# First norm of the attention taken from the mixer's transposed rows, one scatter chunk a slot, and two attention slots placed inside the last mixer slots

### Which function is being tuned?

```python
mod = (_silu(L0_c) @ L0_wmod).reshape(L0_c.shape[0], 6, 1, -1)
h = _layernorm(x, axis=-1) * (1 + ca) + sa
x = x + ga * _L0_attn_ref(h, ...)          # Mamba-2: h + mixer(h)
h = _layernorm(x, axis=-1) * (1 + cb) + sb
x = x + gb * _L0_ffn_ref(h, ...)           # top 2 of 8 experts, comb * keep
mod = (_silu(L1_c) @ L1_wmod).reshape(L1_c.shape[0], 6, 1, -1)
h = _layernorm(x, axis=-1) * (1 + ca) + sa
x = x + ga * _L1_attn_ref(h, ...)          # softmax attention, one head of 128
h = _layernorm(x, axis=-1) * (1 + cb) + sb
x = x + gb * _L1_ffn_ref(h, ...)           # top 2 of 8 experts, F = 512, layer norm
```

### What was edited?

- `h_next`, a new SBUF tensor, holds the first norm's rows of layer 1, transposed, for all sequences. In the mixer, ScalarE writes it with a second eviction of bank 6 right behind that of `h_all`, with the scale and shift of layer 1; `s_aev` is raised behind both. Query, key and value read `h_next`; the query of sequence s waits for `s_aev` (`next_ready`).
- Removed from the attention: the first norm's statistics, power, shift, four normed chunks, four transposes and `h3`. In the path that is not taken, they are computed in a block of their own.
- `groups`: four groups of 4 chunks, then eight of 2.
- Scatters: `scatters_at` gives each chunk a slot, one a slot for groups of 4 and one each 0.75 slot for groups of 2, never ahead of slot e + 5. Two chunks fall into slots 23, 26, 30, 32, 34 and 36; one into each other slot from 8 to 29, none into 31, 33 and 35.
- The power of the second norm stands at the end of slot e, behind that slot's scatters.
- Attention slots -2 and -1 run inside mixer slots 34 and 35, through `between`, ahead of the last steps of those slots (on ScalarE ahead of the evictions of bank 6).
- ScalarE computes one exponential of a single column in slot m = -9.

```diff
@@ mixer: gpsimd, scalar, vector and tensor bodies @@
-            def body(s, b, c):
+            def body(s, b, c, between=None):
...
@@ mixer, scalar body, ahead of "if s in turned" @@
+                if between:
+                    between()
...
@@ mixer, scalar body @@
                         ins = ac.activation(h_all[:, tb, at:at + P], bank[6][:, 3 * P:4 * P], ACT.Identity,
                                             scale=mod[:, 0, 4, tb:tb + 1], bias=mod[:, 0, 3, tb:tb + 1])
+                        ins = ac.activation(k.h_next[:, tb, at:at + P], bank[6][:, 3 * P:4 * P], ACT.Identity,
+                                            scale=mod[:, 1, 1, tb:tb + 1], bias=mod[:, 1, 0, tb:tb + 1])
                     ins.then_inc(S["s_aev"], 1)
...
@@ mixer, vector and tensor bodies, ahead of 'if ("out", s) in seventh' @@
+                if between:
+                    between()
...
+        k.next_ready = [turned[NC * b + NC - 1 + 4] + 1 for b in range(NB)]
...
@@ layer1 @@
-        groups = [(s, 0, NC) for s in range(5)] + [(s, c, 2) for s in range(5, NB) for c in (0, 2)]
+        groups = [(s, 0, NC) for s in range(4)] + [(s, c, 2) for s in range(4, NB) for c in (0, 2)]
...
+        scatters_at, at = {}, 0.0
+        for q, (s, c0, n) in enumerate(groups):
+            for j in range(n):
+                at = max(at + (1.0 if n == NC else 0.75), end_of[q] + 5)
+                scatters_at.setdefault(int(at), []).append((q, j))
...
             for s in k.mixer_slots:
-                mixer_body(s, s // NC, s % NC)
-                for m in beside.get(s, ()):
-                    body(m, m // NC, m % NC, True)
+                def attention():
+                    for m in beside.get(s, ()):
+                        body(m, m // NC, m % NC, True)
+                if s < NT + 2:
+                    mixer_body(s, s // NC, s % NC)
+                    attention()
+                else:
+                    mixer_body(s, s // NC, s % NC, attention)
...
@@ layer1, gpsimd body @@
-                if m - 1 in ends_at:
-                    q = ends_at[m - 1]
+                for q, j in scatters_at.get(m, ()):
+                    if chunk(m):
+                        wait(pool, "x_new", m)
+                    scatter(q, j)
+                if m in ends_at:
+                    q = ends_at[m]
                     n = groups[q][2]
                     wait(pool, "b_ve", q + 1)
                     wait(pool, "b_xn", q)
                     g.tensor_tensor(rs_b[:, 0:n], ve_b[:, 0:n], k.half_neg[:, 0:n], ALU.pow).then_inc(S["b_rs"], 1)
-                if c == 3 and seq(b + 3):
-                    s = b + 3
-                    wait(pool, "a_ve", s + 1)
-                    wait(pool, "a_nm", s)
-                    wait(pool, "a_xn", s)
-                    g.tensor_tensor(rs_a[:], ve_a[:], k.half_neg[:], ALU.pow).then_inc(S["a_rs"], 1)
-                for j in range(NC):
-                    if m - 5 - j in ends_at and j < groups[ends_at[m - 5 - j]][2]:
-                        if chunk(m):
-                            wait(pool, "x_new", m)
-                        scatter(ends_at[m - 5 - j], j)
...
@@ layer1, scalar body: the first exponential, and what goes @@
+                    ac.activation(eexp[:, 0:1], ones[:, 0:1], ACT.Exp)
...
-                    for i in range(NC):
-                        ins = ac.activation(xn_a[:, i, :], x[:, s * NC + i, :], ACT.Identity, scale=rs_a[:, i:i + 1], bias=nm_a[:, i:i + 1])
-                    ins.then_inc(S["a_xn"], 1)
...
-                    ac.activation(h3[:, s % 2, :], bank_of(("h3", s))[:], ACT.Identity, scale=mod[:, 1, 1, s:s + 1], bias=mod[:, 1, 0, s:s + 1]).then_inc(S["u_act"], 1)
...
@@ layer1, vector body @@
-                    v.scalar_tensor_tensor(out=nm_a[:], in0=mv_a[:].rearrange("p c t -> p (c t)")[:, 0::2], scalar=-1.0, in1=rs_a[:],
-                                           op0=ALU.mult, op1=ALU.mult).then_inc(S["a_nm"], 1)
...
-                    for i in range(NC):
-                        v.bn_stats(st_a[:, i, :], x[:, s * NC + i, :]).then_inc(S["a_stats"], 1)
...
@@ layer1, tensor body @@
-            def query(s):
+            def query(s, first):
                 bank_free(pe, ("q", s))
-                read(pe, ("h3", s))
-                t_.matmul(bank_of(("q", s))[:], wq, h3[:, s % 2, :], start=True, stop=True).then_inc(S["u_mm"], 1)
+                if first:
+                    wait(pe, "s_aev", k.next_ready[s])
+                t_.matmul(bank_of(("q", s))[:], wq, h_next[:, s, :], start=True, stop=True).then_inc(S["u_mm"], 1)
...
-                if c == 1 and seq(b + 2):
-                    turned(b + 2)
```

More of the change, by code:

```diff
@@ L300, in body, with body_then @@
                     g_.tensor_tensor(rs1[:], ve1[:], half_neg[:], ALU.pow).then_inc(S["l1_rs"], 1)
[L302 removed]
+            def body_then(s, b, c, between=None):
+                body(s, b, c)
+                if between:
+                    between()
+            return body_then
         def scalar_program(act):
@@ L1233, in _ @@
                 kept["gpsimd"](pool)
+                for s in range(NB):
+                    wait(pool, "n_ve", s + 1)
+                    wait(pool, "n_xn", s)
+                    g.tensor_tensor(rs_a[:], ve_a[:], k.half_neg[:], ALU.pow).then_inc(S["n_rs"], 1)
                 before = again(body)
@@ L1336, in _ @@
                 kept["scalar"](act)
+                for s in range(NB):
+                    wait(act, "n_t", s + 1)
+                    ac.activation(h_next[:, s, :], bank[0][:], ACT.Identity, scale=mod[:, 1, 1, s:s + 1], bias=mod[:, 1, 0, s:s + 1]).then_inc(S["n_h"], 1)
                 before = again(body)
@@ L1474, in body @@
                     v.tensor_scalar(ve_b[:, 0:n], mv_b[:, s % 2, c0:c0 + n].rearrange("p c t -> p (c t)")[:, 1::2], EPS, None, ALU.add).then_inc(S["b_ve"], 1)
-                if c == 3 and seq(b + 3):
-                    s = b + 3
-                    wait(dve, "a_mv", NC * s)
-                    for i in range(NC):
-                        v.bn_stats(st_a[:, i, :], x[:, s * NC + i, :]).then_inc(S["a_stats"], 1)
-                    wait(dve, "a_stats", NC * (s + 1))
-                    wait(dve, "a_nm", s)
-                    for i in range(NC):
-                        v.bn_aggr(mv_a[:, i, :], st_a[:, i, :]).then_inc(S["a_mv"], 1)
-                    wait(dve, "a_mv", NC * (s + 1))
-                    wait(dve, "a_rs", s)
-                    v.tensor_scalar(ve_a[:], mv_a[:].rearrange("p c t -> p (c t)")[:, 1::2], EPS, None, ALU.add).then_inc(S["a_ve"], 1)
                 if m - 1 in ends_at:
@@ L1557, in _ @@
                 kept["vector"](dve)
+                for s in range(NB):
+                    wait(dve, "n_mv", NC * s)
+                    for i in range(NC):
+                        v.bn_stats(st_a[:, i, :], x[:, s * NC + i, :]).then_inc(S["n_stats"], 1)
+                    wait(dve, "n_stats", NC * (s + 1))
+                    wait(dve, "n_xn", s)
+                    for i in range(NC):
+                        v.bn_aggr(mv_a[:, i, :], st_a[:, i, :]).then_inc(S["n_mv"], 1)
+                    wait(dve, "n_mv", NC * (s + 1))
+                    v.tensor_scalar(ve_a[:], mv_a[:].rearrange("p c t -> p (c t)")[:, 1::2], EPS, None, ALU.add).then_inc(S["n_ve"], 1)
+                    wait(dve, "n_rs", s + 1)
+                    wait(dve, "n_t", s)
+                    for i in range(NC):
+                        ins = v.tensor_scalar(xn_a[:, i, :], x[:, s * NC + i, :], mv_a[:, i, 0:1], rs_a[:, i:i + 1], ALU.subtract, ALU.mult)
+                    ins.then_inc(S["n_xn"], 1)
                 n_step[0] = 0
@@ L1745, in body @@
                     value(b + 1)
-                if c == 1 and seq(b + 2):
-                    turned(b + 2)
                 if c == 2 and seq(b + 2):
-                    query(b + 2)
+                    query(b + 2, first)
                 if c == 3 and seq(b + 2):
@@ L1771, in _ @@
                 kept["tensor"](pe)
+                for s in range(NB):
+                    wait(pe, "n_xn", s + 1)
+                    wait(pe, "n_h", s)
+                    for i in range(NC):
+                        mm = nc.tensor.transpose(bank[0][:, i * P:i * P + P], xn_a[:, i, :], ident[:])
+                    mm.then_inc(S["n_t"], 1)
+                wait(pe, "n_h", NB)
                 before = again(body)
```

39 lines of the change are left out of this document (10 added, 29 removed).

### Where does the old version spend its time?

How to read it: one execution, slowest core, us unless ns; L and a number is a source line. 1 busy time by engine, 2 the same in 40 slices (tenths; PEclk the granted TensorE clock), 3 DMA queues, 4 the chain that set the end, 5 groups by cost and what they waited for, 6 DMA issues and landing times.

```text
span 660.2 us, 13896 instructions
## 1 busy us (share of the span) xinstructions
PE 558.9 (85%) x3533; PEld 464.5 (70%) x3533; DVE 435.1 (66%) x1646; ACT 355.3 (54%) x975; POOL 273.4 (41%) x326
## 2 busy tenths in 40 slices
PE   5789998989999999878699898876299999999593
PEld 3567777777777778766377666755299999999441
DVE  3534758585858575667488767867466666666257
ACT  4657373838384737243566566543056656656224
POOL 2211323232324141422012545777456666666333
PEclk9779999999999999879799999997599999999887
DMA  8499999990000000000171001111222222222383
GB/s 285 133 224 171 162 168 175 161 191 27 1 17 0 17 1 17 1 16 1 38 221 64 29 30 33 40 47 50 58 59 70 68 72 67 72 71 68 91 214 106
DMA packets 76003, 55.05 MB, mean 83 GB/s; under 512 B 10520, under 2 KB 68888, under 8 KB 75664
## 3 DMA queue, kind: packets, MB, share of 16 engines
q1 hardware_dynamic: 70352, 43.39, 34.7%
q0 software_dynamic: 4320, 8.99, 4.1%
q10 hardware_dynamic: 1248, 1.71, 0.7%
HBM read 40.88 MB, written 31.58 MB: 110 GB/s over the span
## 4 chain that ended last, share of the span: by engine, by line
PE 50%; issue 19%; DVE 16%; POOL 7%; DMA 4%; ACT 3%; ACTq 0%; DVEq 0%; POOLq 0%; SPq 0%
PE bank L1792 10%; PE bank L1810 10%; PE bank L634 3%; POOL queue L1200 3%; PE bank L636 3%; PE bank L736 3%; PE bank L635 3%; PE bank L1667 2%; PE bank L1683 2%; PE bank L733 2%; DMA arena<-in_conv_w 1%; PE bank L1783 1%; PE bank L728 1%; PE bank L1648 1%; PE bank L1673 1%
## 5 line engine op out<-in xcount | busy, mean ns | idle before, releaser
L1243 POOL DMA_INDIRECT results<-arena x71 | 75.9, 1070 | 55.6 <-ACT arena L1352 51.2
L280 POOL TENSOR_TENSOR arena<-arena,half_neg 128x1 f32<-128x1 f32 x32 | 17.5, 547 | 193.2 <-ACT arena L407 193.2
L1792 PE MATMUL bank<-front,arena 128*128 128x128 f32 x568 | 78.0, 281 | 1.2 <-issue 0.6
L1810 PE MATMUL bank<-h_all,front 128*128 x568 | 76.8, 279 | 0.1
L1792 PEld LDWEIGHTS bank<-front,arena 128*128 128x128 f32 x568 | 70.6, 196 | 3.9 <-issue 3.1
L1200 POOL DMA_INDIRECT queue<-arena,pos x64 | 63.2, 988 | 20.3 <-issue 14.4
L634 PE MATMUL bank<-h_hi,wc_hi 128*128 128x512 f32 x128 | 59.8, 467 | 13.5 <-ACT arena L401 12.2
L1810 PEld LDWEIGHTS bank<-h_all,front 128*128 128x128 f32 x568 | 69.9, 194 | 0.4 <-issue 0.3
L1574 DVE COPY arena<-arena 128x516 f32 x71 | 35.9, 506 | 43.4 <-PE bank L1792 34.8
L401 ACT ACTIVATE arena<-bank,arena 128x512 f32<-128x512 f32 x32 | 22.0, 687 | 59.8 <-PE bank L636 59.7
L635 PE MATMUL bank<-h_hi,wc_lo 128*128 128x512 f32 x128 | 52.8, 412 | 0.0
(11 more groups left out here) (272 smaller groups left out, 1471.6 us busy)
## 6 DMA issues: line engine op xcount, KB each, us to landing
queue<-in_pad_rows SPq DMA_DIRECT2D x8, 2178.0 KB, 35.3
arena<-queue SPq DMA_DIRECT2D x71, 66.0 KB, 1.9
rows<-mod_rows SPq DMA_DIRECT2D x8, 384.0 KB, 6.2
x_keep<-x SPq DMA_DIRECT2D x8, 256.0 KB, 2.0
arena<-in_w SPq DMA_DIRECT2D x1, 2048.0 KB, 9.1
h_all<-in_w SPq DMA_DIRECT2D x1, 2048.0 KB, 7.9
h_all<-results SPq DMA_DIRECT2D x8, 256.0 KB, 4.8
arena<-results SPq DMA_DIRECT2D x8, 256.0 KB, 5.3
```

The lines of the kernel that those rows point to most:

```text
L1243: pool.indirect_dma_start(k.results, bass.IndirectOffsetOnAxis(ap=xg[:, c, D:D + 1].bitcast(I32), axis=0), yw[:, c, :], None).then_inc(S[f ...
L1792: mm = t_.matmul(bank[(2 if g < NG // 2 else 6) + p][:, g * P:g * P + P], wc[:, p, g * P:g * P + P], xt[:, p, :], start=True, stop=True)
L1810: mm = t_.matmul(bank[4 + p][:, 0:D], ht[:, p, g * P:g * P + P], w2[:, e, g, :], start=(g == 0), stop=(g == NG - 1))
```

### How fast was the old version?

| | |
|---|---|
| median of 3 runs | 661.21 us (659.46 to 667.43) |
| the profiled execution | 662.07 us, its span 660.2 us |
| busy: PE, DVE, ACT, POOL | 558.9, 435.1, 355.3, 273.4 us |
| mean granted clock of PE | 0.937 of 2.4 GHz |

### What was predicted before the run?

No single engine was taken to bind the span; GpSimd was said to set the attention's end. From 662.07 us, -4.4 - 1.3 - 8.4 - 2.5 - 5.0 = -21.6 gave 640.5 us, range 635 to 649.

### Did it help?

Run time went down by 3.2%.

The changed kernel takes **642.04 us** (median of 10 runs, 640.64 to 643.28), the kernel before 662.9 us (median of 10 runs beside it). The ratio is 0.9683, with a 95% interval of 0.9656 to 0.9709. The forecast was 640.5 us, from 635 to 649. The profiled execution took 640.27 us with a span of 638.5 us, 21.7 us shorter than the span before.

The account below looks back on a forecast made before the run.

Parts of the forecast that it names:

- The four terms of the attention: Attention stretches between x updates, T(m) being chunk m's: -1.3 to T(4), -8.4 to T(16), -2.5 to T(20), -5.0 after.
- the end of the mixer: Last mixer slots up to chunk 0's transposes: first norm's work and waits go, -4.4 us, bounds -1 and -6.
- The term -1.28 for the table load: End of the mixer: the exponential's table load moves to slot 28, where ScalarE has nothing due, -1.28 us.
- Two slots inside: Mixer slots 34 and 35: running two attention slots inside them gives -0.4 us, between +1 and -1.
- The two evictions in the last slots: Last three mixer slots: nothing covers ScalarE's added eviction there, +1.0 us.
- The rival that the mixer's end gives little: End of the mixer: evictions behind attention work cost what the norm gave, -1 instead of -4.4, 643.9 us; chance 0.10.
- both holes of a sequence: T(4) to T(16): TensorE's two holes a sequence, waits for each norm's rows, both go; 13.6 us a sequence, -8.4 us.
- T(20) to the last scatter: End of the attention: GpSimd's scatters, powers and 0.8 us idle make 56.8 against 61.8 us, -5.0, bounds -1 and -5.8.
- Mixer slots at nothing: Mixer: ScalarE's extra eviction, 0.34 us each, is hidden in 29 slots; price 0, bounds 0 and +9.9 us.
- the slower rival: Mixer: the second eviction delays the products and TensorE runs at half clock, 679 us; chance 0.03.
- Scatters stretch: End of the attention: scatters take 10% longer beside a denser VectorE, 5.2 us comes back, 645.7 us; chance 0.12.
- Lockstep stays: Attention: holes come from the order of three engines, not the first norm; -14.6 in all, 647.5 us; chance 0.15.

Follow-up runs that it names:

- e3: The changed kernel with the old groups, the old scatter slots and the old place of the second norm's power: 641.61 us, ratio 0.9699 to the kernel before.
- e4: The kernel before with the first norm's power moved behind the slot's scatters on GpSimd, nothing else: 652.97 us, ratio 0.9873.
- e2: The changed kernel with attention slots -2 and -1 behind the mixer slots again, as before the change: 640.23 us, ratio 0.9669 to the kernel before.
- e5: The changed kernel without the early single-column exponential of slot 28: 641.25 us, ratio 0.968 to the kernel before.
- e1: The kernel before with the second eviction of bank 6 in all 32 mixer slots, its output unused: 661.62 us against 661.56, ratio 1.0003.
- e7: The changed kernel with nine more four-wide powers on GpSimd, in slots 23 to 31: 650.57 us, ratio 0.9847 to the kernel before.
- e8: The changed kernel with nine more four-wide powers on GpSimd, in slots 9 to 17: 643.83 us, ratio 0.9737 to the kernel before.
- e9: The changed kernel with two more evictions a slot in 24 mixer slots, into spare buffers: 641.2 us, ratio 0.9707 to the kernel before.

### Why was the prediction right, and where not?

**The number.** 640.5 against 642.04 us, and the direction; the range held it. The four terms of the attention came out within 0.7 us each: -1.43 for -1.3, -8.26 for -8.4, -3.11 for -2.5, -5.18 for -5.0. The reading behind them, TensorE's own 13.3 to 13.6 us a sequence against a pace of 15, is what carried the forecast. Its price for the second group of a sequence, +0.9 us, was too high: e3 puts it at 0.35. For T(0) to T(4) the runs show that the gain belongs to the first norm (11.69 us in e3 too, 13.12 in e4); that it is the statistics on VectorE is argued, not shown.

**The step that failed: the end of the mixer**, -4.4 forecast, -2.33 measured. The sum stopped at the transposes of chunk 0, which came 4.0 us sooner behind M, and put at nothing what follows them: there the half clock cost 1.7 us. Without the slots inside the prediction had -4.0, and the gain was 3.05 (e2). Three pieces of its sum were wrong.
- The term -1.28 for the table load was not there to be had by the new exponential (e5: 21.57 against 21.58). The prediction added TensorE's wait of 3.04 us and ScalarE's load of 1.28 us as if one followed the other. Both lie on the way to the first exponential. From M to that exponential it was 318.13 - 306.37 = 11.76 us before and 314.20 - 305.26 = 8.94 after, -2.82; ScalarE's copies and load, 1.64 + 1.28, are 2.92.
- "Two slots inside", -0.4, was +0.7 (e2), in its bounds. The prediction named the mechanism, evictions behind an exponential and the query copy with TensorE waiting for them, but not the half clock behind the wait.
- The two evictions in the last slots cost 0.5 (e1), not 1.0.

That the spans differ by 21.7 us where the sum said 21.6 is partly luck: the 2.1 us that the end of the mixer fell short came back from the stretch to M (1.1), from T(16) to T(20) (0.6) and in small pieces. The rival that the mixer's end gives little was half true.

**The attribution of -8.4.** The prediction removed both holes of a sequence in one sum, one for the first norm, the other because scatters start later in a slot. The runs part them: with the first norm gone the old schedule gives the same 40.92 us (e3), and with the first norm kept the reorder alone gives 3.5 of the 8.3 (e4). The two causes overlap: the harm came from the first norm's power waiting at the head of GpSimd's queue, and either removing it or moving it behind the scatters ends that. The new schedule had nothing left to do there.

**T(20) to the last scatter.** The forecast 56.8 us was met (56.71), and e7 shows that GpSimd sets it. The walk that led to it was off in two places: GpSimd's last longer wait is ahead of slot 23,

```profile
399.79 0.72 POOL L1244 TENSOR_TENSOR rs_b<-ve_b,half_neg 128x2 f32<-128x2 f32 x1 [0.79 <-DVE ve_b L1479]
```

and then it never waits by more than 0.31 us, so the 0.8 us of idle time that the walk put at slot 26 lies earlier; and the room ahead of slot 17 is smaller than I took it to be (e8). The reading of the kernel before was off too. The scatter at 409.68 is not the fourth sequence's first but belongs to slot 19, the third sequence's last chunk, held back by the first norm's power. From there 42 scatters run, 53.0 us at the prediction's rate, so that 2.1 us are idle and not 4.6. The forecast of 56.8 us did not rest on this count, but what was won did not come from idle time as the prediction had it: of the 5.2 us, 2.5 are the two scatters that now lie ahead of T(20) and 1.2 the four-wide power.

**Mixer slots at nothing.** Right, and with room: one eviction in a slot (e1) or three (e9) leave the first 28 slots where they were, so the slower rival is out.

**Scatters stretch.** They don't. From T(20) to the last scatter VectorE's busy share rose from 0.75 to 0.83, and a scatter took 984 ns in the mean, against 986 before (GpSimd's rows of this stretch, before and after):

```profile
L1200 POOL DMA_INDIRECT queue<-arena,pos x42 | 41.4, 986 | 14.1 <-issue 9.8 <-DVE x L1445 2.9 <-DVE arena L1494 0.9
L1224 POOL DMA_INDIRECT queue<-arena,pos x40 | 39.3, 984 | 12.7 <-issue 9.1 <-DVE x L1456 2.1 <-DVE arena L1487 0.6
```

The Trainium skill's warning (GPSIMD Engine Reference, Key points) of contention with VectorE is not borne out by these rows at a size that counts.

**Lockstep stays.** Out: the sequences take 13.5 to 13.8 us, and VectorE's waits for the power fell from 11.1 to 1.5 us.

### What carries over to other kernels?

When an instruction with an outside wait stands at the head of an in-order queue, price what is queued behind it, not its own microsecond: moving a power of 1.0 us behind two scatters, once a sequence, was worth 8 us of 661. When two engines' waits end in the same event, take the larger chain, not their sum, and before adding work that brings a table load forward look for idle time that would have covered it. When work is pulled into the slots of another stage, check on each engine which of the two the next waiter needs: putting two short evictions ahead of an exponential in two slots brought T(0) 5.4 us forward, 1.7 of them by keeping TensorE at its full clock.

### What did the runs show of the hardware that I had not expected?

Two waits of 2.3 and 2.1 us on TensorE with 2.7 us of work between them were followed by scores at 1.2 GHz (1.91 us instead of 1.02), which delayed the update by 1.7 us; with waits of 0.83 us and none the clock stayed at 2.4 GHz. In e2_outside and in the kernel before, the same loss fell a slot earlier. And the stretch behind the last scatter takes 186.5 to 188.8 us over the fourteen profiled executions, though its instructions are the same. The two kernels that were profiled twice repeat to 0.3 us there (188.48 and 188.19, 187.17 and 187.27), so it is not plain chance; in the pair compared above 1.2 us of it is the clock at the first two tiles, and what sets the rest stays open. An edit of 3 us ahead of it can't be judged by the total alone.
